# Last layer's attention on Trainium2: scores, running-maximum softmax and weighted sum in one pass over the edges

**Trace summary.** How to read it: one execution, slowest core, us unless ns; L and a number is a source line. 1 busy time by engine, 2 the same in 40 slices (tenths; PEclk the granted TensorE clock), 3 DMA queues, 4 the chain that set the end, 5 groups by cost and what they waited for, 6 DMA issues and landing times. The chain is left out here.

```text
span 7155.3 us, 101761 instructions
## 1 busy us (share of the span) xinstructions
PE 4402.2 (62%) x20442; PEld 3133.2 (44%) x20442; DVE 4448.9 (62%) x12047; ACT 2570.0 (36%) x6398; POOL 4877.6 (68%) x4987
## 2 busy tenths in 40 slices
PE   5655455298997988889999985000078800003998
PEld 1211111166776767767667764000067700002666
DVE  7755455676877875559867765554346644454776
ACT  0133222164665223332255554444323300033555
POOL 0377677266776877778777676776767677776664
PEclk9655555589999999999999997555589955556999
DMA  1000000056997548975499966997779833367998
GB/s 18 6 2 2 6 2 2 14 163 188 310 308 230 144 142 301 306 252 144 131 377 395 365 193 203 309 310 243 210 253 312 294 108 102 96 195 232 368 357 299
DMA packets 568721, 1411.93 MB, mean 197 GB/s; under 512 B 166037, under 2 KB 324434, under 8 KB 568642
## 3 DMA queue, kind: packets, MB, share of 16 engines
q0 software_dynamic: 215840, 524.84, 25.6%
q1 hardware_dynamic: 296066, 578.31, 24.0%
q10 hardware_dynamic: 56736, 308.03, 10.5%
HBM read 940.06 MB, written 470.69 MB: 197 GB/s over the span
## 5 line engine op out<-in xcount | busy, mean ns | idle before, releaser
L1089 POOL DMA_INDIRECT in_n<-seg_d,ends_d x1955 | 1902.9, 973 | 720.6 <-issue 583.4
L1133 ACT COPY xT_n<-ps_n 128x512 f32<-128x512 f32 x975 | 509.1, 594 | 1480.6 <-PE ps_n L1106 1480.6
L1146 ACT ACTIVATE u_n<-u_n,scale_n 128x256 f32<-128x256 f32 x1564 | 796.6, 595 | 1.9 <-ACT u_n L1146 1.9
L1119 PE MATMUL ps_n<-w_root,xT_n 128*128 128x256 f32 x3128 | 763.6, 395 | 51.9 <-DVE u_n L1228 51.9
L1119 PE MATMUL ps_n<-w_g,xT_n 128*128 128x256 f32 x3128 | 759.1, 393 | 57.2 <-DVE u_n L1209 56.7
L1119 PEld LDWEIGHTS ps_n<-w_root,xT_n 128*128 128x128 f32 x3128 | 585.8, 194 | 179.4 <-issue 93.2
L1119 PEld LDWEIGHTS ps_n<-w_g,xT_n 128*128 128x128 f32 x3128 | 582.2, 193 | 185.8 <-issue 101.1
L1228 DVE TENSOR_TENSOR u_n<-ps_n,in_n 128x512 f32<-128x512 f32 x588 | 403.0, 685 | 403.3 <-DMA in_n<-seg_d,ends_d 265.1
L977 PE MATMUL ps_e<-acc_e,carry_d 128*128 128x260 f32 x10 | 4.6, 546 | 1047.1 <-DVE acc_e L897 785.2
L610 POOL DMA_INDIRECT sorted_lo<-outrec_lo,to_lo x400 | 383.2, 958 | 322.7 <-ACT to_lo L548 288.6
L1106 PE MATMUL ps_n<-ident,in_n 128*128 128x128 f32 x3910 | 487.1, 275 | 126.5 <-DVE in_n L1189 62.6
(11 more groups left out here) (350 smaller groups left out, 9311.4 us busy)
## 6 DMA issues: line engine op xcount, KB each, us to landing
in_n<-x SPq DMA_DIRECT2D x195, 768.0 KB, 7.1
seg_d<-acc_e SPq DMA_DIRECT2D x800, 130.0 KB
in_n<-x SPq DMA_DIRECT2D x130, 780.0 KB, 9.5
x<-u_n ACTq DMA_DIRECT2D x130, 768.0 KB
y<-u_n ACTq DMA_DIRECT2D x130, 768.0 KB
in_n<-y SPq DMA_DIRECT2D x130, 768.0 KB, 7.5
x<-u_n ACTq DMA_DIRECT2D x65, 780.0 KB
in_n<-in_x_dram SPq DMA_DIRECT2D x65, 768.0 KB, 7.2
```

The source lines that it names most:

```text
L1089: pool.indirect_dma_start(out=inp[s][0][0:pp, q, :], out_offset=None, in_=ins[0][0][:, :], in_offset=bass.IndirectOffsetOnAxis(ap=o.ends[0 ...
L1119: last = pe.matmul(out_ps[0:pp, g, q * D:(q + 1) * D], xT[:, s % 2, g, z:z + pp], matrix[:, c, :], start=(bias is None and c == 0), stop=( ...
L1133: last = act.copy(xT[:, s % 2, g, 0:m * D], turn_ps[:, g, 0:m * D])
L1146: last = act.activation(u[s][0:pp, q, 0:D], u[s][0:pp, q, 0:D], ACT.Identity, bias=scale[0:pp, s, q, 1:2], scale=scale[0:pp, s, q, 0:1])
```

**Timings so far.**

| What | Value |
|---|---|
| time before, median of 3 runs (range) | 7168.15 us (7166.1 to 7181.62) |
| the profiled execution: its own time, its span | 7157.06 us, 7155.3 us |
| granted TensorE clock, mean over the span | 0.779 of full speed |
| busy share PE, DVE, ACT, POOL | 62%, 62%, 36%, 68% |
| all gathers and other work of `attention()` up to the end of its 200 steps, 5735 to 6252 us | 517 us |

**Reference program.**

```python
xw = x @ W
e = jax.nn.leaky_relu((xw @ a_src)[src] + (xw @ a_dst)[dst], 0.2)
m = jax.ops.segment_max(e, dst, num_segments=n)
ex = jnp.exp(e - m[dst])
s = jax.ops.segment_sum(ex, dst, num_segments=n)
alpha = ex / (s[dst] + 1e-16)
agg = jax.ops.segment_sum(alpha[:, None] * xw[src], dst, num_segments=n)
```

**Patch.**

`attention()` and the call of `edge_pass("e5", ...)` give way to one `attention_pass("e5", seg_d)`. Per step there are again two gathers (source row into one of 24 slots, destination row into one of 8) and three dot products. After every eighth step DVE updates the running maximum `m` of the eight columns and sends the exponents to ACT, which takes `Exp` of them (edge weight, self-loop weight, and the decay by which older sums shrink when the maximum rises). ACT multiplies the source rows, still in place, by their weights; DVE adds them, ten steps behind the dots, to the running sum times the decay; ACT divides each sum by its running total into `res`, and SP stores `res`. At the end a partition's first segment is joined with what earlier partitions hold of it, by a 128x128 matrix of shares. The loops of DVE, ACT and SP are unrolled, where the old ones were loops on the engines.

```diff
--- before.py
+++ after.py
...
-        def attention():
+        def attention_pass(name, seg):
 
             BIG = 1e30
-            row_used = idx_ready
+            SRC = 3 * SLOTS
...
+            exp_in, exp_out, sums_ready = sum_ready
+            halves = (stored, stored_odd)
             with ExitStack() as tmp:
...
-                e, es_, m, f, b, t1, pen, penn = (sb("att_" + n, [P, T], F32, tmp) for n in ("e", "es", "m", "f", "b", "t1", "pen", "penn"))
+                both = sb("att_both", [P, 2, SLOTS], F32, tmp)
...
                 def _(pool):
                     for n in range(T):
                         i, k = divmod(n, SLOTS)
-                        pool.wait_ge(row_used[k].sem, row_used[k].at(i))
-                        for j, idx in enumerate((ed.gather, ed.dst)):
+                        pool.wait_ge(dots_done[k].sem, dots_done[k].at(i))
+                        if n >= SRC:
+                            pool.wait_ge(msg_ready[k].sem, msg_ready[k].at(i - SRC // SLOTS + 1))
+                        for rows, idx in ((srow[:, n % SRC, :], ed.gather), (drow[:, k, :], ed.dst)):
                             pool.indirect_dma_start(
-                                out=rowa[:, k, j, :], out_offset=None, in_=y3[:, :],
+                                out=rows, out_offset=None, in_=y3[:, :],
                                 in_offset=bass.IndirectOffsetOnAxis(ap=idx[:, n:n + 1], axis=0)).then_inc(gathered[k].sem, 16)
+                    for h in range(2):
+                        for k in range(SLOTS):
+                            c = halves[h][k]
+                            pool.wait_ge(c.sem, c.at(16 * ((ITERS + 1 - h) // 2)))
+                    pool.wait_ge(ready.sem, ready.at(1))
+                    pool.indirect_dma_start(
+                        out=headrow[:, :], out_offset=None, in_=seg[:, :],
+                        in_offset=bass.IndirectOffsetOnAxis(ap=ed.head[:, 0:1], axis=0),
+                        bounds_check=EP - 1, oob_is_err=False).then_inc(put_head.sem, 16)
+                    pool.wait_ge(ready.sem, ready.at(2))
+                    pool.indirect_dma_start(
+                        out=seg[:, :], out_offset=bass.IndirectOffsetOnAxis(ap=ed.head[:, 0:1], axis=0),
+                        in_=headrow[:, :], in_offset=None, bounds_check=EP - 1, oob_is_err=False).then_inc(put_head.sem, 16)
+                    pool.wait_ge(put_head.sem, put_head.at(32))
+
+                @block.sync
+                def _(sp):
+                    for n in range(T):
+                        i, k = divmod(n, SLOTS)
+                        sp.wait_ge(row_ready[k].sem, row_ready[k].at(i + 1))
+                        sp.dma_start(seg[0:EP, :].rearrange("(p t) d -> t p d", t=T)[n], res[:, n % (2 * SLOTS), :]).then_inc(halves[i % 2][k].sem, 16)
+                    for h in range(2):
+                        for k in range(SLOTS):
...
-                    with dve.Fori(0, ITERS) as i:
-                        for k in range(SLOTS):
-                            dve.wait_ge(gathered[k].sem, gathered[k].at(i * 32 + 32))
-                            for h, (j, v) in enumerate(((0, va), (1, va), (1, vb))):
-                                ins = dve.scalar_tensor_tensor(junk[:, k, h, :], rowa[:, k, j, :], 1.0, v[:, :], ALU.mult, ALU.mult,
-                                                               accum_out=score[:, h, bass.ds(i * SLOTS + k, 1)])
...
-                    link(dve, dve.tensor_scalar(diag[:, 1, :], ident[:, :], b[:, 0:1], None, ALU.mult))
+                    link(dve, dve.tensor_tensor(headmask[:, :], ed.inhead[:, :], ed.end[:, :], ALU.mult))
+                    dve.memset(headrow[:, :], 0.0).then_inc(ready.sem, 1)
+
+                    def dots(n):
+                        i, k = divmod(n, SLOTS)
+                        dve.wait_ge(gathered[k].sem, gathered[k].at(i * 32 + 32))
+                        for h, (rows, v) in enumerate(((srow[:, n % SRC, :], va), (drow[:, k, :], va), (drow[:, k, :], vb))):
+                            ins = dve.scalar_tensor_tensor(junk[:, k, h, :], rows, 1.0, v[:, :], ALU.mult, ALU.mult,
+                                                           accum_out=score[:, h, n:n + 1])
+                        ins.then_inc(dots_done[k].sem, 1)
+
+                    def exponents(j):
+                        a, b = j * SLOTS, (j + 1) * SLOTS
+                        x = expo[:, j % 2]
+                        dve.wait_ge(dots_done[SLOTS - 1].sem, dots_done[SLOTS - 1].at(j + 1))
+                        link(dve, dve.tensor_tensor(both[:, :, :], score[:, 0:2, a:b], score[:, 2:3, a:b].broadcast_to([P, 2, SLOTS]), ALU.add))
+                        link(dve, dve.scalar_tensor_tensor(both[:, :, :], both[:, :, :], 0.2, both[:, :, :], ALU.mult, ALU.max))
+                        link(dve, dve.tensor_tensor(low[:, :], both[:, 0, :], both[:, 1, :], ALU.max))
+                        link(dve, dve.tensor_tensor_scan(m[:, a + 1:b + 1], pen[:, a:b], low[:, :], m[:, a:a + 1], ALU.add, ALU.max))
+                        link(dve, dve.tensor_tensor(low[:, :], m[:, a:b], m[:, a + 1:b + 1], ALU.subtract))
+                        dve.tensor_scalar(x[:, 2, :], low[:, :], 0.0, None, ALU.min)
+                        dve.tensor_tensor(x[:, 0:2, :], both[:, :, :], m[:, a + 1:b + 1].rearrange("p (o t) -> p o t", o=1).broadcast_to([P, 2, SLOTS]),
+                                          ALU.subtract).then_inc(exp_in.sem, 1)
+
+                    def sums(j):
+                        a, b = j * SLOTS, (j + 1) * SLOTS
+                        x = ex[:, j % 2]
+                        s = j % 2 * SLOTS
+                        dve.wait_ge(exp_out.sem, exp_out.at(j + 1))
+                        link(dve, dve.tensor_tensor(decay[:, a:b], x[:, 2, :], ed.same[:, a:b], ALU.mult))
+                        link(dve, dve.tensor_tensor_scan(total[:, a + 1:b + 1], decay[:, a:b], x[:, 0, :], total[:, a:a + 1], ALU.mult, ALU.add))
+                        link(dve, dve.scalar_tensor_tensor(z[:, a:b], total[:, a + 1:b + 1], 1e-16, x[:, 1, :], ALU.add, ALU.add))
+                        link(dve, dve.reciprocal(rec[:, a:b], z[:, a:b]))
+                        for k in range(SLOTS if j > 1 else 0):
+                            dve.wait_ge(halves[j % 2][k].sem, halves[j % 2][k].at(16 * (j // 2)))
+                        dve.tensor_tensor(res[:, s:s + SLOTS, D], x[:, 1, :], rec[:, a:b], ALU.mult).then_inc(sums_ready.sem, 1)
+
+                    def add(n):
+                        i, k = divmod(n, SLOTS)
+                        last = acc_ready[(k - 1) % SLOTS]
+                        dve.wait_ge(msg_ready[k].sem, msg_ready[k].at(i + 1))
+                        dve.wait_ge(row_ready[k].sem, row_ready[k].at(i))
+                        dve.wait_ge(last.sem, last.at(i + (k > 0)))
+                        dve.scalar_tensor_tensor(acc[:, k, :], acc[:, (k - 1) % SLOTS, :], decay[:, n:n + 1], msg[:, k, :],
+                                                 ALU.mult, ALU.add).then_inc(acc_ready[k].sem, 1)
+
+                    lag = SLOTS + 2
+                    for n in range(T + lag):
+                        if n < T:
+                            dots(n)
+                            if n % SLOTS == SLOTS - 1:
+                                exponents(n // SLOTS)
+                        if n % SLOTS == 1 and SLOTS < n < T + SLOTS:
+                            sums(n // SLOTS - 1)
+                        if n >= lag:
+                            add(n - lag)
+
+                    m_head, z_head, most, neg, eh, carried, zf, rz, fac = (col[:, q:q + 1] for q in range(9))
+                    link(dve, dve.tensor_scalar(diag[:, 0, :], ident[:, :], m[:, T:T + 1], None, ALU.mult))
...
                 @block.scalar
                 def _(act):
-                    act.wait_ge(chain.sem, marks["sub"])
-                    act.activation(e[:, :], e[:, :], ACT.Exp).then_inc(act_step.sem, 1)
-                    act.activation(es_[:, :], es_[:, :], ACT.Exp).then_inc(act_step.sem, 1)
+                    def weigh(j, k):
+                        n = j * SLOTS + k
+                        act.wait_ge(acc_ready[k].sem, acc_ready[k].at(j))
+                        act.activation(msg[:, k, :], srow[:, n % SRC, :], ACT.Copy, scale=ex[:, j % 2, 0, k:k + 1]).then_inc(msg_ready[k].sem, 1)
+
+                    def divide(j, k):
+                        n = j * SLOTS + k
+                        act.wait_ge(acc_ready[k].sem, acc_ready[k].at(j + 1))
+                        if j > 1:
+                            act.wait_ge(halves[j % 2][k].sem, halves[j % 2][k].at(16 * (j // 2)))
+                        act.activation(res[:, n % (2 * SLOTS), 0:D], acc[:, k, :], ACT.Copy, scale=rec[:, n:n + 1]).then_inc(row_ready[k].sem, 1)
+
+                    for j in range(ITERS):
+                        act.wait_ge(exp_in.sem, exp_in.at(j + 1))
```

(142 more changed lines are left out.)

**Predicted.** POOL's issue of gathers was taken to bound the stage. Removing 295 us and adding a 38 us tail saves 257 us, so 7168 - 257 = 6911 us, with 6890 to 6955 in 8 of 10 cases.

**After the run.** The edit saved 3.6% of the run time.

The kernel took 6918.37 us (median of 4 runs, 6906.4 to 6920.01), against 7169.05 us before (4 runs, 7166.1 to 7181.62): a ratio of 0.9643, 95% interval 0.9627 to 0.966. It is 250.7 us faster. The forecast was 6911 us, with a range of 6890 to 6955.

A forecast was written before the change was run, and what follows sets the result against it.

The forecast's parts named there:

- gathers at some 1.28 us each set the pace: In both attention stages before the last node pass, POOL's issue sets the pace: 400 gathers fill 517 us, gaps included.
- 295 us between the last gather of the attention and the node pass would go: Old stretch from 6248.0 to 6543.4 us, all on the path: 21.6 us softmax without gathers, 250 us gathers, a tail.
- the other work fits under a step of 2.57 us: In the joined pass, DVE, ACT and DMA work all fits under two gathers, so POOL stays the limit, at 513 to 520 us.
- The DMA share of 0.52: DMA's busy share in the joined pass, put near 0.52 from 0.35 and 0.68 in the two old stretches.
- How much work DVE and ACT have per step: Joined pass, per step: DVE 1.9 to 2.1 us; ACT two passes of 0.507 us, about 1.05 us.
- the small operations: DVE's twelve small operations per eight steps of the joined pass, estimated at about 0.3 us a step.
- The new tail: After the last gather: landing, dots, exponents, weighings, divisions, last ten additions, stores, joining of head rows; put at 38 us.
- The sum: Whole saving: 295 us removed less 38 us of new tail, 257 us, so 7168 - 257 = 6911 us.
- The strongest way to the other side: Joined pass: DVE-ACT-DVE waits hold back gather slots, over 3.9 us a step, kernel 7190 us; slower was given 0.03.
- its milder form: Joined pass: the same DVE-ACT-DVE waits make a step 2.8 us, kernel 6957 us; no chance of its own given.

**Why the prediction was right.**

The main cause: the stage is paced by POOL's issue of gathers, about 1.29 us each (0.99 us and a gap of 0.30 us), and the change drops 200 of 600 gathers while hiding all else, but for a tail of 34.7 us, under the 400 that are left. With the second gather of the source rows put back into the joined pass, and nothing else changed, the kernel took 7146.3 us, 228 us more than the 6918.4 us of the changed kernel and only 22.6 us less than the kernel before.

- **That POOL's issue binds, and not the bytes.** It was said that gathers at some 1.28 us each set the pace. Right: a third gather a step that brought only 16 bytes a row cost 243 us, no less than the 228 us of one that brought the full rows of 1 KB. The Trainium skill's page "Perfetto Trace Analysis", section "DMA Instruction — SWDGE (GPSIMD)", says that the span which the profiler shows for such a DMA ends when the descriptors have been generated, not when the data has moved. The trace agrees: the last gather's span ended at 6262.23 us, and the dot product that waits for it began at 6264.03 us.
- **That 295 us between the last gather of the attention and the node pass would go.** Right: in its place stands a new tail of 34.7 us.
- **That the other work fits under a step of 2.57 us.** Right: the 400 gathers took 516.4 us, where 513 to 520 were forecast, and POOL waited only 4.6 us for another engine. The DMA share of 0.52 came out as reckoned.
- **How much work DVE and ACT have per step.** This step was sized too high. DVE was put at 1.9 to 2.1 us and was busy for 1.75 us (349.94/200): its three dots and the addition took 1.52 us from the first start to the last end (6261.54 to 6263.06 us), where 1.13 and 0.485 us had been added up, and the small operations are left with 0.23 us a step instead of 0.3. In a kernel that left out the gather of destination rows, and so had one gather a step, DVE set the pace, at 1.74 us a step. ACT was put at 1.05 us and was busy for 0.80 us (159.29/200), because its passes over 128x256 begin 0.40 us apart though each shows 0.49 us. Neither engine bound, so it cost the forecast nothing.
- **The new tail.** It was put at 38 us and took 34.7 us. The eight weighings mixed with eight divisions went at 0.80 us a pair instead of the 1.0 us that the durations suggest. Of the 34.7 us, 10.9 us lie between POOL's last work of the stage and the node pass; no run tells why.
- **The sum.** 257 us were forecast for the stage, and from first gather to the node pass it went from 808.7 to 551.1 us, 257.6 us. That it fits to within 1 us is partly luck: the tail was 3.3 us shorter than forecast, and the 400 gathers took 3.1 us longer than before (516.4 against 513.3 us), for which the sum had no term. The median of the whole kernel fell by 250.7 us; the 7 us between this and the stage's gain lie within the scatter of the other stages (the start of this one alone lies between 5734.1 and 5745.8 us, over six kernels).
- **The strongest way to the other side**, a round trip DVE to ACT to DVE that would hold a step at 3.9 us, or at 2.8 us in its milder form. Measured were 2.58 us. With one gather a step instead of two, the same round trip ran at 1.74 us a step, so it had over 0.8 us of room. The time given for this case doesn't follow from its step: 3.9 us a step makes 266 us more than 2.57, which gives 7177 us and not 7190.

What the prediction left unsaid is that its two sources of gain aren't a sum. It took the whole stretch away in one subtraction, which was right for this change. With the two passes kept and the second one stripped of its gathers, the kernel gained only 98.1 us, as its additions and weighings still took 163 us; the joined pass with all 600 gathers gained 22.6 us.

**What to carry to other kernels.**

Where one engine issues without a releaser (here POOL, 0.30 us behind every gather) and the others wait for what it fetches, count its instructions, not the bytes (with 128 rows each, a gather of 16 bytes a row was no cheaper than one of 1 KB): that count times the time per instruction, with the gap, is the stage. Leaving out some of its instructions pays fully only if what ran beside them finds other instructions to run under; look at what the stage would cost without them (here 0.815 us a step on DVE) before crediting them whole. And take an engine's time per step from the distance between starts, not from the sum of spans that overlap.

**What the runs showed of the hardware that was not expected.**

- The issue of an indirect gather of 128 rows took POOL nearly the same time for 16 bytes a row (mean 0.965 us) as for 1 KB a row (mean 0.986 us). Fewer rows saved little too: the last gather of the node pass ahead of the attention brings 80 rows (50,000 nodes leave 80 behind the full tiles of 128), and it took 0.90 us in all six kernels, where most gathers of 128 rows take 0.95 us. The line of the joined pass with a full third gather:

```profile
5712.00 0.90 POOL L1090 DMA_INDIRECT in_n<-seg_d,ends_d  x1 [0.30 <-issue]
```

- The mean issue time of a gather moved a little between kernels, 0.961 us in the one with three full gathers a step and 0.987 us in the one with two. Single gathers take up to 1.2 us and most 0.95 us. No run here tells why.
- Between POOL's last DMA of the edge pass and its first gather in the node pass lay 10.9 us in the changed kernel, 10.4 us before, 6.2 us in both kernels with a third gather a step, 10.4 us in the joined pass without the gather of destination rows and 2.75 us in the two passes without gathers in the second. In between POOL only waits for this last DMA, which landed after 2.4 or 2.5 us, and the program goes on to the next stage. The 4.7 us by which the tail is shorter with the full third gather (30.0 against 34.7 us) are this difference alone. The cause of the up to 8 us stays open.
